# SyncE copies part of the last group's source rows, and a ring of eight groups in the feature pass

### What is the reference?

```python
# first half: relational convolution, layer norm
W_rel = einsum('rb,bdf->rdf', w_comp, weight)
agg = segment_sum(h[src] * norm, etype * n_nodes + dst, num_segments=n_rels * n_nodes)
h1 = layernorm(x + relu(einsum('rnd,rdf->nf', agg.reshape(...), W_rel) + h_bias + h @ loop_weight))
# second half: edge features, two batch norms over all edges, mean over the edges of a node
e = (h1[dst] - h1[src]) @ theta_w.T + h1[src] @ phi_w.T
e = relu(bn0(e)) @ fc1_w.T
e = relu(bn1(e))
y = relu(segment_sum(e, dst) / maximum(count(dst), 1) + h1)
return layernorm(h1 + y)
```

### Which lines change?

SyncE copies, row by row from HBM to HBM (`early_d`), 1024 rows of `x` in the first gather stage (24 per group) and 512 rows of `btab` in the second (12 per group, three behind each window load). They are the rows of the last group's first eight and first four tiles; one transfer each then brings them into `early`, and GpSimd leaves those tiles' gathers out. The second stage's last six groups stay in SBUF, in slots of a ring of eight, where two stayed before; the feature pass loads the other 43 whole, where it loaded 47 in two halves. ScalarE takes the node statistics of unit 8 at the end and leaves 7 and 9 to VectorE. Some semaphores are merged, and loops have longer unrolled tails.

```diff
+    SLOTS = 8
+    HELD = 6
+    FIRST_SLOT = 5
+    TURNS = NG // SLOTS
...
+        early_d = nc.dram_tensor("early_d", [P * TPP, D], F32, kind="Internal").ap()
...
-        BIG_N = 15 * 1024
+        BIG_N = SLOTS * GROUP
...
+        def by_slots(eng, body):
+
+            for i in range(SLOTS):
+                body(i, i, 0)
+            with eng.Fori(1, TURNS) as j:
+                for n in range(SLOTS):
+                    body(SLOTS * j + n, n, j)
+            body(NG - 1, 0, TURNS)
+
+        def slot_at(n):
+            return (FIRST_SLOT + n) % SLOTS
+
+        def held(i):
+            return isinstance(i, int) and i < HELD
+
+        def stage_of(g, h):
+            return slot_at(g - (NG - HELD)) if isinstance(g, int) and g >= NG - HELD else h
...
-        STATS_ACT = (1, 3, 5, 7, 9)
+        STATS_ACT = (1, 3, 5, 8)
...
+        EARLY_X, ROWS_X = TPP, 24
+        EARLY_B, ROWS_B = TPC, 12
+
+        def early_rows(eng, table, r, n):
+
+            nodes = nc.values_load_multi_w_load_instructions(
+                early_src[0:1, bass.ds(r, n)], engines=[eng.engine], min_val=0, max_val=N - 1,
+                skip_runtime_bounds_check_because="it is a node")[1]
+            for j in range(n):
+                eng.dma_start(early_d[bass.ds(r + j, 1), :], table[bass.ds(nodes[j], 1), :]).then_inc(early_out, 16)
+
+        def early_part(g, part, parts, tiles, rows):
+
+            full = P * tiles // rows
+            if not tiles:
+                return 0, 0
+            if not isinstance(g, int) or g < full:
+                return rows * g + rows // parts * part, rows // parts
+            left = P * tiles - rows * full
+            if g == full and left:
+                assert left % parts == 0
+                return rows * full + left // parts * part, left // parts
+            return 0, 0
+
+        def early_landed(eng, g, tiles, rows):
+
+            full = P * tiles // rows
+            if not tiles:
+                return
+            if not isinstance(g, int) or 0 < g <= full:
+                take(eng, early_out, 16 * rows)
+            elif g == full + 1 and P * tiles > rows * full:
+                take(eng, early_out, 16 * (P * tiles - rows * full))
+
+        def load_early(eng, tiles):
+            eng.dma_start(early[:, 0:tiles, :], early_d[0:P * tiles, :].rearrange("(t p) d -> p t d", p=P)).then_inc(early_in, 16)
+
+        def rows_of(g, h, t, tiles):
+            return early[:, t, :] if last(g, NG) and t < tiles else G[:, h, t, :]
...
+                early_landed(sp, g, EARLY_X, ROWS_X)
+                for part in range(3):
+                    r, n = early_part(g, part, 3 if not isinstance(g, int) or g < P * EARLY_X // ROWS_X else 1, EARLY_X, ROWS_X)
+                    if n and (part == 0 or n == ROWS_X // 3):
+                        early_rows(sp, x, r, n)
+                if isinstance(g, int) and g == P * EARLY_X // ROWS_X + 1:
+                    load_early(sp, EARLY_X)
+            sp.dma_start(early_src[0:1, :], src[(NG - 1) * GROUP:(NG - 1) * GROUP + TPP * P].rearrange("(o e) -> o e", o=1)).then_inc(early_nodes_in, 16)
+            sp.wait_ge(early_nodes_in, 16)
...
-            with sp.Fori(1, NG // 2 - 1) as i:
+            with sp.Fori(1, NG // 2 - 3) as i:
...
+            sp.wait_ge(early_in, 16)
+            sp.wait_ge(bst_out[0], 16 * (NBU - NBU // 2))
+            sp.wait_ge(bst_out[1], 16 * (NBU // 2))
...
+                        r, n = early_part(g, k, CPG, EARLY_B, ROWS_B)
+                        if n:
+                            early_rows(sp, btab, r, n)
+                    if EARLY_B and isinstance(g, int) and g == P * EARLY_B // ROWS_B + 1:
+                        load_early(sp, EARLY_B)
+                by_pairs(sp, NG, one, tail=3)
...
+            take(sp, dig_free, 2)
+            take(sp, aw_free, CPG)
             sp.wait_ge(stored[0], 16 * EVEN)
             sp.wait_ge(stored[1], 16 * ODD)
 
-            def load_halves(i, h, use):
-                if isinstance(i, int) and i < 2:
+            def load_slot(i, n, turn):
+                if held(i):
                     return
-                for n in range(2):
-                    c = slice(n * GROUP // 2, (n + 1) * GROUP // 2)
-                    take(sp, half_free)
-                    sp.dma_start(stage[:, h, c], spill[bass.ds(NG - 1 - i, 1), :, c].rearrange("o p n -> (o p) n")).then_inc(half_in[h][n], 16)
+                if not (isinstance(i, int) and i < SLOTS):
+                    take(sp, slot_free)
+                sp.dma_start(stage[:, slot_at(n), :], spill[bass.ds(NG - 1 - i, 1), :, :].rearrange("o p n -> (o p) n")).then_inc(slot_in[slot_at(n)], 16)
 
             def load_e(i, h, use):
                 if isinstance(i, int) and i < 2:
                     return
                 take(sp, st_free)
-                sp.dma_start(stage[:, h, :], spill[bass.ds(i, 1), :, :].rearrange("o p n -> (o p) n")).then_inc(st_in[h], 16)
-            by_pairs(sp, NG, load_halves)
-            take(sp, half_free, 4)
+                sp.dma_start(stage[:, h, :], spill[bass.ds(i, 1), :, :].rearrange("o p n -> (o p) n")).then_inc(slot_in[h], 16)
+            by_slots(sp, load_slot)
+            take(sp, slot_free, SLOTS)
...
-                        take(pool, g_free)
+                        if g == NG - 1 and k < EARLY_X // TPC:
+                            continue
+                        take(pool, g_free, 1 + EARLY_X // TPC if g == NG - 1 and k == EARLY_X // TPC else 1)
...
-                    take(pool, g_free)
+                    if g == NG - 1 and k < EARLY_B // TPC:
+                        continue
+                    take(pool, g_free, 1 + EARLY_B // TPC if g == NG - 1 and k == EARLY_B // TPC else 1)
...
-                    reached(pe, "pe", x_gathered[CPG * h + k], 16 * TPC * (use + 1))
+                    if last(g, NG) and k < EARLY_X // TPC:
+                        reached(pe, "pe", early_in, 16)
+                    else:
+                        reached(pe, "pe", x_gathered[CPG * h + k], 16 * TPC * (use + 1))
...
-                        reached(pe, "pe", b_gathered[CPG * h + k], 16 * TPC * (use + 1))
+                        if last(g, NG) and k < EARLY_B // TPC:
+                            reached(pe, "pe", early_in, 32)
+                        else:
+                            reached(pe, "pe", b_gathered[CPG * h + k], 16 * TPC * (use + 1))
...
-                    if k % 2 == (1 if first else 0):
-                        pe.sem_inc(half_free, 1)
+                    if k == (CPG - 1 if first else CPG // 2):
+                        pe.sem_inc(slot_free, 1)
...
-            by_pairs(act, NG, store_e)
+                act.dma_start(spill[bass.ds(g, 1), :, :].rearrange("o p n -> (o p) n"), stage[:, stage_of(g, h), :]).then_inc(stored[h], 16)
+            by_pairs(act, NG, store_e, tail=HELD // 2)
...
-            def relu_e(i, h, use):
-                first = isinstance(i, int) and i == 0
-                for n in range(2):
-                    if not first_use(use):
-                        reached(act, "act", half_in[h][n], 16 * use)
+            def relu_e(i, n, turn):
+                s = slot_at(n)
+                if not held(i):
+                    reached(act, "act", slot_in[s], 16 * (turn + 1 if n >= HELD else turn))
+                for part in range(2):
                     take(act, hot_free)
-                    c = slice(n * GROUP // 2, (n + 1) * GROUP // 2)
-                    if first:
-                        c = slice(n * GROUP // 2, n * GROUP // 2 + CHUNK)
-                        act.activation(hot[:, h, c], stage[:, h, c], ACT.Relu, bias=small[:, 6:7],
+                    c = slice(part * GROUP // 2, (part + 1) * GROUP // 2)
+                    if first_use(i):
+                        c = slice(part * GROUP // 2, part * GROUP // 2 + CHUNK)
+                        act.activation(hot[:, n % 2, c], stage[:, s, c], ACT.Relu, bias=small[:, 6:7],
                                        scale=small[:, 5:6]).then_inc(hot_ready, 1)
-                        c = slice(n * GROUP // 2 + CHUNK, (n + 1) * GROUP // 2)
-                    act.activation(hot[:, h, c], stage[:, h, c], ACT.Relu, bias=small[:, 6:7],
+                        c = slice(part * GROUP // 2 + CHUNK, (part + 1) * GROUP // 2)
+                    act.activation(hot[:, n % 2, c], stage[:, s, c], ACT.Relu, bias=small[:, 6:7],
                                    scale=small[:, 5:6]).then_inc(hot_ready, 1)
-            by_pairs(act, NG, relu_e)
+            by_slots(act, relu_e)
```

More of the change, by code:

```diff
@@ L98, in gnn_kernel @@
     assert TPC * TPR == 2 * TPG and NC == NG // 2 + 1 and NR == (NC - 1) * TPC + 2
-    assert TPC * R == P and NW == NG
+    assert TPC * R == P and NW == NG and NG == SLOTS * TURNS + 1 and HELD == SLOTS - 2
     ctx = ExitStack()
@@ L146, in gnn_kernel @@
         G = sb("G", [P, 2, TPG, D])
+        early = sb("early", [P, TPP, D])
+        early_src = sb("early_src", [1, P * TPP], I32)
```

(130 more changed lines are left out.)

### What does the profiler show before the change?

How to read it: one execution, slowest core, us unless ns; L and a number is a source line. 1 busy time by engine, 2 the same in 40 slices (tenths; PEclk the granted TensorE clock), 3 DMA queues, 4 the chain that set the end, 5 groups by cost and what they waited for, 6 DMA issues and landing times. The chain is left out here.

```text
span 3106.7 us, 43532 instructions
## 1 busy us (share of the span) xinstructions
PE 1960.2 (63%) x10214; PEld 1497.3 (48%) x10215; DVE 1364.2 (44%) x3584; ACT 617.9 (20%) x1021; POOL 1612.7 (52%) x1763
## 2 busy tenths in 40 slices
PE   3656666566656666645455545545555579899997
PEld 2546556555555556622222222222222233399996
DVE  4333333243323333533333334333333357777775
ACT  2111111111111111410000000000001046534444
POOL 5656565666566665246666666666666610092002
PEclk9767777877778777855555555555555579999998
DMA  3222212122122211323333333333333358734442
GB/s 88 55 55 55 57 54 56 53 58 59 49 58 53 57 52 43 89 87 100 102 96 95 95 94 107 95 94 96 107 95 96 93 177 284 253 123 149 142 145 92
DMA packets 131549, 295.74 MB, mean 95 GB/s; under 512 B 35837, under 2 KB 78354, under 8 KB 119200
## 3 DMA queue, kind: packets, MB, share of 16 engines
q1 hardware_dynamic: 73200, 140.32, 14.0%
q0 software_dynamic: 50176, 102.86, 12.9%
q10 hardware_dynamic: 8112, 51.91, 4.2%
HBM read 231.77 MB, written 63.18 MB: 95 GB/s over the span
## 5 line engine op out<-in xcount | busy, mean ns | idle before, releaser
L655 POOL DMA_INDIRECT G<-btab,srcT x784 | 741.3, 946 | 520.3 <-POOLq L56 289.8
L641 POOL DMA_INDIRECT G<-in_x,srcT x784 | 749.1, 955 | 479.2 <-issue 234.1
L864 PE MATMUL PS<-ident,G 128*128 128x128 f32 x784 | 213.1, 428 | 567.7 <-PEq L56 439.1
L864 PEld LDWEIGHTS PS<-ident,G 128*128 128x128 f32 x784 | 140.3, 217 | 661.3 <-issue 661.3
L749 PE MATMUL PS<-BIG 128*128 128x192 f32 (+1 forms) x1584 | 355.4, 372 | 146.1 <-issue 144.9
L738 PE MATMUL PS<-BIG,G 128*128 128x192 f32 x1568 | 367.8, 397 | 84.1 <-PEq L56 48.0
L749 PEld LDWEIGHTS PS<-BIG 128*128 128x128 f32 x1584 | 311.3, 221 | 179.7 <-issue 179.6
L738 PEld LDWEIGHTS PS<-BIG,G 128*128 128x128 f32 x1568 | 334.0, 239 | 98.0 <-issue 97.3
L1003 ACT ACTIVATE BIG<-PS 128x768 f32<-128x768 f32 x196 | 156.9, 811 | 1047.4 <-ACTq L56 914.0
L1435 DVE TENSOR_SCALAR ohT<-PS,node_col 80x512 bf16<-80x512 f32 x196 | 146.4, 747 | 473.1 <-DVEq L56 313.4
L1280 DVE TENSOR_TENSOR ACC<-ACC,PS 128x24 f32 x784 | 135.1, 172 | 497.9 <-DVEq L56 384.8
(11 more groups left out here) (182 smaller groups left out, 1839.5 us busy)
## 6 DMA issues: line engine op xcount, KB each, us to landing
spill<-BIG ACTq DMA_DIRECT2D x49, 1024.0 KB
BIG<-spill SPq DMA_DIRECT2D x94, 512.0 KB, 5.4
BIG<-spill SPq DMA_DIRECT2D x47, 1024.0 KB, 4.8
G<-in_x,srcT POOLq DMA_INDIRECT x784
G<-btab,srcT POOLq DMA_INDIRECT x784
typ_i<-in_edge_type SPq DMA_DIRECT2D x97, 128.0 KB
BIG<-atab SPq DMA_DIRECT2D x196, 60.0 KB
atab<-BIG SPq DMA_DIRECT2D x12, 384.0 KB
```

The source lines that it names most:

```text
L641: nc.gpsimd.indirect_dma_start(out=G[:, g % 2, t, :], out_offset=None, in_=x, in_offset=bass.IndirectOffsetOnAxis(ap=srcT[:, TPG * g + t:T ...
L655: nc.gpsimd.indirect_dma_start(out=G[:, g % 2, t, :], out_offset=None, in_=btab[:, :], in_offset=bass.IndirectOffsetOnAxis(ap=srcT[:, TPG ...
L864: pe.matmul(PS[:, 2 + k, q * TILE:(q + 1) * TILE], G[:, h, TPC * k + q, :], ident[:, :], start=(q == 0), stop=False, is_transpose=True, sk ...
```

### What were the times without the change?

| what | value |
|---|---|
| time, median of three runs | 3099.02 us (3098.81 to 3099.53) |
| the profiled execution: its own time and its span | 3108.51 us and 3106.7 us |
| TensorE matmuls, weight loads | 1960.2 us (63%), 1497.3 us (48%) |
| GpSimd busy | 1612.7 us (52%) |
| VectorE busy, ScalarE busy | 1364.2 us (44%), 617.9 us (20%) |
| DMA, mean over the span | 95 GB/s |

### Did it help?

Run time went up by 16.7%.

The changed kernel takes 3614.79 us (median of ten runs, 3600.99 to 3635.08) against 3098.81 us for the kernel before in the same comparison: a ratio of 1.1667, 95% interval 1.1641 to 1.1694. The profiled execution took 3621.33 us, its span is 3619.5 us.

The account below looks back on a forecast made before the run. GpSimd was taken to pace both gather stages and TensorE the feature pass. Savings of 8 + 5 + 5 us less 1 us for register loads gave 17 us, so 3099 - 17 = 3082 us, range 3070 to 3096.

Parts of the forecast that it names:

- SyncE's copies fit into a group: First gather stage: 24 copies at 0.62 us take 15 us, within a group period of about 24 us, off the path.
- a charge of 1 us: Both gather stages: the open cost of SyncE's register loads, subtracted from the savings as 1 us.
- The way to a slower kernel that I named: First stage: small copies sharing DMA engines and SyncE delay 42 groups by 1 us each, 3124 us; slower by over 0.2%: 0.11.
- The feature pass: Feature pass: ring of eight, six groups kept and 43 loads remove most of TensorE's remaining 6.5 us idle; 5 us saved.
- The end: End of the kernel: the moved node statistics save nothing, counted as zero.
- the saved gathers: Last group of both gather stages: eight and four gathers fewer at 1.25 us each, counted as 8 and 5 us saved.
- The reading beneath them: Gather stages: TensorE's last wait ends about 2 us after the last gather, so GpSimd's savings reach the end almost whole.

### Why was the prediction wrong?

The forecast was 3082 us, 17 us faster; the kernel takes 3614.79 us, 516 us slower.

**The step that failed: SyncE's copies fit into a group.** I priced a copy like one of SyncE's four type loads, 0.62 us, made 15 us of 24 copies, set that against a group period of about 24 us, and put the copies off the path with a charge of 1 us. In the trace after, 24 copies take 25.45 us in one group and 33.16 in the next, and with the x rows, the type loads and the register loads SyncE needs 33.8 us per group. The register loads, which I charged with 1 us in all, take 0.67 us each at the median, three to a group in the first stage. The waits of SyncE that the profile lists between 200 and 1100 us fall from 438.5 us (at least) to 9.0: it has become the engine that paces both gather stages. The x rows and the windows stand behind the copies in its program. I had counted on x rows fetched two groups ahead; TensorE now starts on them 2.08 us after their issue. It waits 594.6 us for the x rows, against 120.8 before, and 490.1 us for the windows, against 1.5. The first stretch, up to the second stage's first gather, grows by 340.8 us, the second stage by 186.7.

**That this is the cause was shown from both sides.** Without the copies, and all else kept, the kernel takes 0.9960 of the time before. With at least as many small packets, but few issues on SyncE, it takes 1.0066. With register loads in place of the copies, so that SyncE has no time left but copies no row, it takes 1.1019. So the main cause is SyncE's time, not the number of packets on the DMA engines. Against the kernel without copies, the busy SyncE alone reproduces 231.6 of the first stage's 327.0 us and 83.0 of the second's 176.2 us; the packets alone go with 1.5 and 17.5 us. In the second stage, then, less than half is reproduced by an experiment, and how the remainder of both divides was not settled. The way to a slower kernel that I named, small copies that hold up each of 42 groups by 1 us (3124 us), named the DMA engines and SyncE together and allowed 25 us where 516 were lost.

**Why a copy costs so much.** With row numbers from registers it is four instructions on SyncE, address arithmetic, two moves and the issue, which alone takes 0.52 us at the median, beside its share of a register load. In a quick stretch eight copies took 6.04 us, 0.76 each; the average over a group was 1.06 to 1.38 us. At the quick price 24 copies come to 18.2 us (an estimate), which could still have fitted into a group of 24 us with the x rows and type loads; at the average price they did not. So my price was too low twice: a copy takes more than a type load when SyncE runs freely, and more again in the mean of a group, and why it does that is open. With 12 copies per group, in the first stage alone, SyncE was full too: 1.44 and 1.86 us a copy, 2.5 us of listed waits in 900, and 1.0195 of the time before. The Trainium skill, DMA: Bandwidth & Descriptors, section "Issuing engines are not separate DMA queues", says that the time to initiate a transfer is usually small beside the transfer itself. Here the time to initiate is what counted, 25.45 and 33.16 us for the 24 copies of a group; how long their transfers took was not measured.

**The feature pass: mechanism right, size too small.** I counted 5 us from the ring of eight and 43 loads in place of 47. TensorE lost its 6.5 us of waits inside the pass, and its busy time fell by 4.4 us as well: 187.2 to 176.3 us, and 175.4 to 176.2 us in the four runs that kept the ring and changed the copies. What shortened the busy time was not tried.

**The end: a term that I set to zero.** I counted nothing for the node statistics that ScalarE leaves to VectorE. What follows the second batch norm took 392.4 us in place of 396.2, 3.8 us less, and 392.4 to 392.9 us in the four runs that changed the copies. No run took this edit alone, so that it gave the 3.8 us is not shown.

**Not shown: the saved gathers.** I counted 8 and 5 us for the twelve tiles that GpSimd leaves out. No run here had copies in place and SyncE at rest, so these terms are neither confirmed nor refuted; they are 13 us beside 528 us that the two gather stages lost. The reading beneath them was wrong in part. I took TensorE's wait that ends at 2495.64 us in the kernel before for a wait for the last gather, 2 us behind it. It ends 3.0 us behind it (2492.64 us), and the transpositions of seven chunks still start from there on (2495.64, 2499.42, 2503.17, 2507.20, 2510.95, 2514.70 and 2517.76 us). A group has four chunks, so the one at 2495.64 us belongs to the group before the last, whose gathers were over when the last group's sixteen began at 2470.61 us. TensorE did not wait there for rows of the last group; for what it waited was not followed. The first batch norm does come 31.6 us after the start of the last gather in both kernels (2491.7 to 2523.3 us and 3019.2 to 3050.8 us).

### What carries over to other kernels?

Before work is moved to an idle queue, count its instructions per iteration, register loads and address arithmetic among them, and set them at the price of the busy stretch against the idle time of that queue per iteration. Here four large loads in a short burst took 0.62 us each to issue, and a run of 24 row copies 1.06 to 1.38 us each. Then look at what stands behind the new work in the same program: a load that was prompt because its queue was idle becomes late for its reader as soon as the queue is full. Leave a margin, too: at the quick price of 0.76 us the copies seemed to fit and did not. How large a margin is enough was not tried.

### What was not expected of the hardware?

SyncE's instructions took longer at some times than at others. Two stretches of the changed kernel, from SyncE's timeline over 627 to 633.1 us and over 662 to 672 us:

```profile
627.08 6.04 SPq L504 DMA_DIRECT2D early_d<-in_x  x8
```

```profile
661.50 8.25 SPq L504 DMA_DIRECT2D early_d<-in_x  x5
```

0.76 us a copy in the first, 1.65 in the second. The view by stretches (GpSimd is the fifth of the busy times, with its instructions in brackets) has two gathers in 627 to 633 us and seven in 662 to 672:

```profile
627.00:633.00 6.00, 5.93 (x22) 5.70 (x23) 0.00 (x0) 1.31 (x3) 1.36 (x2) 0.61 0.02 2
...
662.00:672.00 10.00, 5.56 (x47) 4.49 (x45) 4.03 (x16) 0.81 (x1) 6.61 (x7) 0.84 0.21 53
```

TensorE shows the like in the kernel with 12 copies per group in the first stage alone, where products that usually follow each other at once stand apart with nothing but their own issue between them:

```profile
612.84 2.85 PE L844 MATMUL PS<-BIG 128*128 128x192 f32 x16
...
618.87 0.48 PE L833 MATMUL PS<-BIG,G 128*128 128x192 f32 x1 [0.97 <-issue]
620.31 0.48 PE L833 MATMUL PS<-BIG,G 128*128 128x192 f32 x1 [0.96 <-issue]
622.45 0.48 PE L833 MATMUL PS<-BIG,G 128*128 128x192 f32 x1 [1.66 <-issue]
```

It would explain why a copy was dearer with 12 per group than with 24: with 24 the gathers stand still for longer (GpSimd's x gathers waited 516.6 us for buffers, and 246.0 with 12), and SyncE works faster meanwhile. What in the gathers stretches the other engines' instructions was not tried and stays open; six gathers were issued between 643 and 651 us while SyncE kept its quick pace.
